# Attention and mixture-of-experts kernel: contexts turned in the maxima's buffer, side jobs spread, weighted sum moved ahead of two scores

**Profiler page.** One profiled execution on the slowest core, in us unless ns is written; L12 is line 12 of the kernel. 1 busy time (PEld: TensorE's weight loads), 2 busy tenths in 40 slices (PEclk: granted clock), 3 DMA queues, 4 the chain that ended last, 5 costly groups with the idle time before them and its releaser, 6 DMA issues. The chain is left out here.

```text
span 1194.7 us, 19230 instructions
## 1 busy us (share of the span) xinstructions
PE 1079.9 (90%) x6000; PEld 432.4 (36%) x6000; DVE 903.8 (76%) x1437; ACT 752.2 (63%) x1408; POOL 406.9 (34%) x475
## 2 busy tenths in 40 slices
PE   1589999999999999999999999983999999999998
PEld 0122222222222222222222222222666566666565
DVE  3797988988988979889889889803776776766762
ACT  1068888887888878888878878881434334334332
POOL 3322334223224223322232240001455554554554
PEclk9989999999999999999999999996999999999999
DMA  3942242351441432523413414000223223223231
GB/s 91 255 105 68 50 109 63 64 107 39 90 106 40 91 78 43 115 55 63 108 46 83 107 29 82 2 2 28 115 90 151 80 89 150 80 89 150 80 122 57
DMA packets 63283, 100.67 MB, mean 84 GB/s; under 512 B 9056, under 2 KB 52832, under 8 KB 61152
## 3 DMA queue, kind: packets, MB, share of 16 engines
q1 hardware_dynamic: 63200, 99.65, 31.3%
HBM read 69.47 MB, written 30.15 MB: 83 GB/s over the span
## 5 line engine op out<-in xcount | busy, mean ns | idle before, releaser
L473 DVE TENSOR_REDUCE neg_max<-max_ps 128x2 f32<-128x1024 f32 x512 | 599.9, 1219 | 57.3 <-PE max_ps L621 54.6
L570 ACT ACTIVATE probs<-ring_ps 128x512 f32<-128x512 f32 x1024 | 541.2, 604 | 120.3 <-PE ring_ps L634 120.1
L634 PE MATMUL ring_ps<-q_rows,k_rows 50*128 50x512 bf16 x1024 | 306.5, 386 | 24.5 <-ACT probs L570 11.4
L621 PE MATMUL max_ps<-k_rows,q_rows 48*128 48x512 bf16 x1024 | 258.2, 393 | 34.7 <-DMA k_rows<-k_scratch 17.2
L646 PE MATMUL pv_ps<-probs,v_ext 128*32 128x512 f32 x2048 | 274.6, 608 | 0.7 <-ACT probs L570 0.7
L795 POOL TENSOR_TENSOR gate_wgt<-gate_act,route_all 128x512 f32<-128x512 f32 x128 | 165.3, 1299 | 136.0 <-ACT gate_act L949 114.1
L634 PEld LDWEIGHTS ring_ps<-q_rows,k_rows 50*128 50x128 bf16 x1024 | 76.3, 93 | 365.3 <-ACT probs L570 273.5
L892 DVE TENSOR_TENSOR hidden<-up_ps,gate_wgt 128x512 f32<-128x512 f32 x128 | 88.2, 690 | 105.8 <-POOL gate_wgt L795 100.1
L949 ACT ACTIVATE gate_act<-gate_ps 128x512 f32<-128x512 f32 x128 | 76.7, 599 | 132.7 <-PE gate_ps L965 129.3
L972 PE MATMUL y_ps<-hidden,w_down 128*128 128x512 f32 x256 | 130.5, 592 | 0.5 <-DVE hidden L892 0.5
L406 POOL CAST max_split<-neg_max 128x32 bf16<-128x32 f32 x32 | 6.7, 209 | 286.7 <-DVE neg_max L473 286.7
(11 more groups left out here) (107 smaller groups left out, 1067.0 us busy)
## 6 DMA issues: line engine op xcount, KB each, us to landing
route_all<-route_scratch SPq DMA_DIRECT2D x16, 2048.0 KB, 7.0
q_scratch<-q_split SPq DMA_DIRECT2D x96, 128.0 KB, 2.4
k_scratch<-k_split SPq DMA_DIRECT2D x96, 128.0 KB, 2.4
q_rows<-q_scratch SPq DMA_DIRECT2D x64, 192.0 KB, 5.2
k_rows<-k_scratch SPq DMA_DIRECT2D x64, 192.0 KB, 6.1
xin<-n_L_attn_embeddings_dram SPq DMA_DIRECT2D x16, 256.0 KB, 2.8
out_dram<-out_sb SPq DMA_DIRECT2D x16, 256.0 KB, 2.4
w_gu<-_L_ffn_gate_up_proj_dram SPq DMA_DIRECT2D x1, 1024.0 KB, 23.7
```

Source lines behind the costliest of these rows:

```text
L473: nc.vector.reduce_max(neg_max[:, half, :, pair, t], max_ps[:, n % 2], AX.X, negate=True).then_inc(max_taken, 1)
L570: nc.scalar.activation(probs[:, u % 2, j], slot(("score", b, GH * u + j)), ACT.Exp, scale=SCALE).then_inc(probs_done, 1)
L621: last = nc.tensor.matmul(max_ps[:, n % 2, r], q_rows[b % 2][rows, half * HALF + pair, t * 128:(t + 1) * 128], k_rows[b % 2][rows, half * ...
L634: nc.tensor.matmul(slot(("score", b, GH * u + j)), k_rows[b % 2][rows, pair, t * 128:(t + 1) * 128], q_rows[b % 2][rows, pair, :], start=T ...
```

**Old kernel.**

| what | value |
|---|---|
| median of 3 runs | 1196.62 us (1195.88 to 1197.32) |
| profiled execution, and its span | 1196.46 us, 1194.7 us |
| busy share of the span: PE, DVE, ACT, POOL | 90%, 76%, 63%, 34% |
| busy in 300 to 400 us: PE, DVE, ACT | 96.31, 86.31, 81.70 us of 100 |
| first score for the maxima; first score for the exponentials | at 33.85 us; at 64.48 us |
| residual addition of the attention (line 423), 16 times | first at 125.2 us, last at 812.0 us, so 45.8 us per batch |

**Task.**

```python
q, k, v = split_heads(layernorm(x) @ w_qkv)          # 16 heads of 8
scores = einsum('bnqd,bnkd->bnqk', q, k) / sqrt(128)
ctx = einsum('bnqk,bnkd->bnqd', softmax(scores), v)
x = x + merge_heads(ctx)
h = layernorm(x)
routed = top2_normalised(softmax(h @ gate_w.T))      # weights of 8 experts
gate, up = split(einsum('th,ehq->teq', h, gate_up_proj))
y = einsum('teq,eqh->teh', silu(gate) * up, down_proj)
x = x + sum(y * routed, experts)
```

**Change tried.** The four turned contexts of a batch leave the ring and take a turn in the double buffer of the maxima, ahead of the two maxima of their unit, on TensorE and on VectorE. The remaining side jobs stand at other turns, none beside another. On TensorE the weighted sum goes ahead of the third score; it was between the third and the fourth. In the first batch VectorE splits the key (GpSimd did), ScalarE's queue writes its parts while the other queue writes those of the query, each part is written once it is there, and GpSimd clears the value tiles (VectorE did). In the steady state the parts are likewise written one by one.

```diff
-    T_STATS, T_X, T_Q, T_K, T_V = -LEAD - 15, -LEAD - 12, -LEAD - 10, -LEAD - 8, -4
+    T_STATS, T_X, T_Q, T_K, T_V = -LEAD - 20, -LEAD - 17, -LEAD - 13, -LEAD - 9, -LEAD - 4
...
-    T_TAKE, T_CTX = 4, 5
+    T_TAKE, T_CTX = 4, 6
...
+    pairs = []
+    for g in range(BEGIN, END):
+        pairs += [("ctx", b, grp) for b, grp in contexts(g)]
+        b, u = unit_at(g, -LEAD)
+        if b is not None:
+            pairs += [("max", b, 2 * u), ("max", b, 2 * u + 1)]
+    pair_at = {job: n for n, job in enumerate(pairs)}
...
+            def pair_of(job):
+                return pair_ps[:, pair_at[job] % 2]
+
+            def wait_pair(pe, job):
+
+                if pair_at[job] >= 2:
+                    pe.wait_ge(pair_taken, pair_at[job] - 1)
...
-                    sp.wait_ge(lo_done, b + 1)
-                    for n, j in enumerate(parts):
-                        sp.dma_start(scratch[b % 2, :, :, n].rearrange("r d p s -> (r d) (p s)"),
-                                     split[:, j]).then_inc(written, 16)
+                    for j in range(PARTS):
+                        sp.wait_ge(part_done[j], b + 1)
+                        for n in range(STACK // D):
+                            if parts[n] == j:
+                                sp.dma_start(scratch[b % 2, :, :, n].rearrange("r d p s -> (r d) (p s)"),
+                                             split[:, j]).then_inc(written, 16)
...
                     if g == T_Q:
...
+                        split_first(q_full, q_rest, q_split, q_taken, q_hi_done, q_rest_done, q_mid_done, q_lo_done)
+                    if g == T_K:
+                        split_first(k_full, k_rest, k_split, k_taken, k_hi_done, k_rest_done, k_mid_done, k_lo_done)
+                    for b, grp in contexts(g):
+                        normal_ctx(b, grp)
                     bm, um = unit_at(g, -LEAD)
                     if bm is not None:
                         take_max(bm, 2 * um)
-                    for grp in range(NG):
-                        b = batch_at(g, T_CTX + NT * grp)
-                        if b is not None:
-                            normal_ctx(b, grp)
-                    if bm is not None:
                         take_max(bm, 2 * um + 1)
...
+                    if g == T_PUT_K:
+
+                        for j, done in enumerate((k_hi_done, k_mid_done, k_lo_done)):
+                            act.wait_ge(done, 1)
+                            for n in range(STACK // D):
+                                if K_PARTS[n] == j:
+                                    nc.scalar.dma_start(k_scratch[0, :, :, n].rearrange("r d p s -> (r d) (p s)"),
+                                                        k_split[:, j]).then_inc(k_written, 16)
...
+                def turn_context(b, grp):
+
+                    pe.wait_ge(ctxT_done, NG * b + grp + 1)
+                    wait_pair(pe, ("ctx", b, grp))
+                    for t in range(NT):
+                        last = nc.tensor.transpose(pair_of(("ctx", b, grp))[:, 0, t * 128:(t + 1) * 128],
+                                                   ctxT[:, t * 128:(t + 1) * 128], ident[:])
+                    last.then_inc(pair_ready, 1)
...
                     if b is not None:
                         score(b, u, 0)
                         score(b, u, 1)
+                    for bc, grp in contexts(g):
+                        turn_context(bc, grp)
                     if bm is not None:
                         score_for_max(bm, 2 * um)
-                    if b is not None:
-                        score(b, u, 2)
                     if bw is not None:
                         weigh(bw, uw)
                     if b is not None:
+                        score(b, u, 2)
                         score(b, u, 3)
```

More of the change, by code:

```diff
@@ L126, in side_jobs, with contexts @@
                 found.append(("maxT", batch_at(g, T_MAXT[half]), half))
-        for grp in range(NG):
-            if batch_at(g, T_CTX + NT * grp) is not None:
-                found.append(("ctx", batch_at(g, T_CTX + NT * grp), grp))
-        return found
+        return found
+    def contexts(g):
+        return [(batch_at(g, T_CTX + NT * grp), grp) for grp in range(NG) if batch_at(g, T_CTX + NT * grp) is not None]
     ring = []
@@ L198, in attention_moe_kernel @@
             ctx_out = sb("ctx_out", [128, 2, NT, H], FP32, one)
-            max_ps = ps("max_ps", [128, 2, 2, S], FP32, one)
+            pair_ps = ps("pair_ps", [128, 2, 2, S], FP32, one)
             ring_ps = ps("ring_ps", [128, RING, S], FP32, one)
@@ L239, in attention_moe_kernel @@
             v_done = sem("v_done", one)
-            max_scored = sem("max_scored", one)
-            max_taken = sem("max_taken", one)
+            pair_ready = sem("pair_ready", one)
+            pair_taken = sem("pair_taken", one)
             max_hi_done = sem("max_hi_done", one)
@@ L251, in attention_moe_kernel @@
             ctxT_done = sem("ctxT_done", one)
-            ctx_ready = sem("ctx_ready", one)
             inv_done = sem("inv_done", one)
-            ctx_done = sem("ctx_done", one)
             x1_done = sem("x1_done", one)
@@ L277, in wait_slot @@
                     pe.wait_ge(v_done, b + 1)
-                elif kind == "maxT":
+                else:
                     pe.wait_ge(maxT_done, 2 * b + k + 1)
-                else:
-                    pe.wait_ge(ctx_done, NG * b + k + 1)
+            def pair_of(job):
[3 more added lines that the diff above has]
+                    pe.wait_ge(pair_taken, pair_at[job] - 1)
             @block.sync
@@ L288, in load_x, with put @@
                     sp.dma_start(xin[:, b % 2], x_v[b]).then_inc(xin_in[b % 2], 16)
-                def put(split, scratch, parts, lo_done, written, b):
+                def put(split, scratch, parts, part_done, written, b):
                     if b >= 2:
@@ L340, in _ @@
                     if b is not None:
-                        put(q_split, q_scratch, Q_PARTS, q_lo_done, q_written, b)
+                        put(q_split, q_scratch, Q_PARTS, (q_hi_done, q_mid_done, q_lo_done), q_written, b)
                     b = batch_at(g, T_PUT_K)
-                    if b is not None:
-                        put(k_split, k_scratch, K_PARTS, k_lo_done, k_written, b)
+                    if b is not None and b > 0:
+                        put(k_split, k_scratch, K_PARTS, (k_hi_done, k_mid_done, k_lo_done), k_written, b)
                     for half in range(2):
@@ L393, in _ @@
                         else:
+                            pool.wait_ge(xn_done, 1)
+                            for v in v_ext:
+                                last = nc.gpsimd.memset(v[:], 0.0)
+                            last.then_inc(v_zeroed, 1)
                             lay_ones(k_rows[0])
@@ L402, in _ @@
                         if b is not None:
-                            pool.wait_ge(max_taken, OPS * b + OPS // 2 * (half + 1))
+                            pool.wait_ge(pair_taken, pair_at["max", b, OPS // 2 * (half + 1) - 1] + 1)
                             if b > 0:
@@ L420, in _ @@
                             pool.wait_ge(x_all_in, 16)
-                        pool.wait_ge(ctx_done, NG * (b + 1))
+                        pool.wait_ge(pair_taken, pair_at["ctx", b, NG - 1] + 1)
                         here = x_all[:, b * S:(b + 1) * S]
@@ L451, in normal_ctx @@
                 def normal_ctx(b, grp):
[L453 to L456, removed]
+                    n = pair_at["ctx", b, grp]
+                    view = pair_of(("ctx", b, grp))[:, 0].rearrange("p (t j i) -> p t j i", t=NT, j=GH)
+                    dve.wait_ge(pair_ready, n + 1)
+                    dve.wait_ge(pair_taken, n)
                     nc.vector.reciprocal(inv_sum[:], view[:, :, :, D]).then_inc(inv_done, 1)
@@ L463, in normal_ctx @@
                         view[:, :, :, 0:D], inv_sum[:].unsqueeze(3).to_broadcast([128, NT, GH, D]),
-                        ALU.mult).then_inc(ctx_done, 1)
+                        ALU.mult).then_inc(pair_taken, 1)
                 def take_max(b, n):
-                    dve.wait_ge(max_scored, OPS * b + n + 1)
+                    dve.wait_ge(pair_ready, pair_at["max", b, n] + 1)
                     half, k = divmod(n, OPS // 2)
@@ L472, in take_max, with split_first @@
                         dve.wait_ge(max_split_done, 2 * (b - 1) + half + 1)
-                    nc.vector.reduce_max(neg_max[:, half, :, pair, t], max_ps[:, n % 2], AX.X,
-                                         negate=True).then_inc(max_taken, 1)
+                    nc.vector.reduce_max(neg_max[:, half, :, pair, t], pair_of(("max", b, n)), AX.X,
+                                         negate=True).then_inc(pair_taken, 1)
+                def split_first(full, rest, parts, taken, hi_done, rest_done, mid_done, lo_done):
+                    dve.wait_ge(taken, 1)
+                    nc.vector.tensor_copy(parts[:, 0], full[:]).then_inc(hi_done, 1)
```

(18 more changed lines are left out.)

**After the run.** Change in run time: +10.8%.

The kernel after takes 1325.29 us (median of 4 runs, 1321.94 to 1331.05) against 1196.58 us: a ratio of 1.1081 with a 95% interval of 1.1034 to 1.1128. The profiled execution took 1331.05 us and spans 1329.2 us.

A forecast was written before the change was run, and what follows sets the result against it. It took ordinary attention units to be bound by a TensorE-ScalarE loop, with VectorE about as long. 1196.6 + 45 (longer units) - 14 (contexts, side jobs) - 4 (start) gave about 1224 us, range 1190 to 1246 us.

The forecast's parts named there:

- the sum: Whole kernel: the predicted time added up as 1196.6 + 45 - 14 - 4, about 1224 us.
- the new place of the weighted sum: Attention stage, TensorE: weighted sum ahead of third score lengthens ordinary units; 45 us added.
- the contexts and side jobs: Attention stage: fewer VectorE waits for turned contexts, value job away from key job; 10 to 20 us back, 14 taken.
- the start: First batch: splitting the key on VectorE and writing from ScalarE's queue saves about 4 us.
- The loop of the weighted sum: Ordinary attention unit, TensorE and ScalarE: third score waits behind the weighted sum; about 0.15 to 0.2 us longer.
- 0.65 + 1.00 + 0.42 + 0.52 = 2.59 us: New ordinary unit: fourth exponential to sum, to third score, to its exponential, then one exponential spacing to the fourth.
- over 256 units that is 38 to 51 us: Attention stage: the 0.15 to 0.2 us growth of an ordinary unit, charged to all 256 units.
- the value job set apart from the key job: Attention stage, side jobs: spreading these two jobs gives perhaps 1 us per batch.
- the next maximum's score waits for the buffer: Attention units with contexts in the double buffer: this new wait lets a context unit shrink by only a little.
- The way to the other side: Attention stage: scores side by side, units at VectorE's 2.4 us, context waits and start gained: 1152 us; faster had chance 0.17.

**Why the prediction was wrong.**

It forecast a slower kernel, 1224 us with a range up to 1246 us; 1325.29 us were measured. The side was right, the size was not, because the largest cost was not in the sum. The sum had 45 us for the new place of the weighted sum, 14 us back for the contexts and side jobs, and 4 us back at the start; for transfers that change their order in the steady state it had nothing.

**The main cause, missing from the sum: the order of the transfers in one queue.** The new places of the side jobs put the writes of the key's parts, and four loads of rows behind them, one turn earlier, which is ahead of the turned maxima in the same queue. The maxima, 16 KB that the next batch's first scores wait for two turns later, then stand behind 768 KB of row loads that are first needed seven turns after their issue. TensorE waited for them 15 times, 82.2 us in all (0.3 us in the kernel before), and ran at a granted clock of 0.50 for some 3 us behind the wait that was looked at. With the key's writes and these loads queued one turn later and nothing else changed, the kernel took 1237.86 us: 87.4 us of the 128.7 us of loss. The prediction read the writes at the start of the kernel alone, and counted the moves of the side jobs as a gain of perhaps 1 us per batch; it did not ask which transfers swap places when one of them moves by a turn. It could have: the loop over the turns in the queue's program has the maxima first, the key's writes after them, and before the change both fell on the same turn. That 1237.86 us lies inside the forecast range is partly luck: there the loop cost less than forecast and the rest of the change gained nothing, and the two misses offset each other in part.

The Trainium skill, page "DMA: Bandwidth & Descriptors", section "Anatomy of one DMA — SWDGE (gpsimd) path", which is on transfers that GpSimd issues, says that the DMA engines do not wait on semaphores: a wait happens on the sequencer that issues. The rows of the queue of SyncE, another path, fit that: the maxima were ready at 438.93 us, and their store was issued at 441.54 us, after the wait for the key's writes (until 439.75 us) and the issue of the four loads. In that batch the late issue is 2.6 us and the slow landing 3.5 us (5.3 instead of 1.75 us); no run took the two apart.

**The loop of the weighted sum: right in the unit, too large in all.** The prediction said that the third score and the weighted sum wait for the same exponential, so that putting the sum first delays the third exponential, and that an ordinary unit grows from 2.4 to 0.65 + 1.00 + 0.42 + 0.52 = 2.59 us. The unit measured 2.61 us after, and 2.39 us with the sum put back between the two scores. The step "over 256 units that is 38 to 51 us" failed: the same move alone in the kernel before cost 26.8 us, and in the new arrangement, with the key's writes one turn later, 1237.86 - 1203.11 = 34.8 us. With the wait for the maxima in place it is worth 10.4 us. The units with side jobs did not grow by 0.2 us: with the sum moved in the kernel before, the nine units of a batch without a side job grew by 2.55 us in all, but the seven with one became 1.1 us shorter.

**The contexts and side jobs: a forecast gain that did not come.** The prediction counted 14 us back, from VectorE's waits for turned contexts and from the value job set apart from the key job. With the key's writes one turn later and the weighted sum back between the two scores, the rest of the change ended at 1203.11 us, 0.5% above the kernel before (interval 0.4% to 0.7%). VectorE's wait for contexts between 100 and 780 us did fall there, from 54.4 to 6.3 us, but its wait for the scores of the maxima rose from 32.5 to 78.4 us. The prediction named a reason and gave it too little weight: the next maximum's score waits for the buffer. In the trace of that kernel TensorE waits there for VectorE (0.75 us in one unit with a context), and the weighted sum stands behind it; the unit took 3.46 us, against 3.19 us in the kernel before. By the lengths of the units, the four contexts cost 0.7 us per batch, and key and value apart cost 0.4 us where 1 us of gain was forecast. These shares are read from the traces; no run took the contexts or a side job alone.

**The start: right.** About 4 us were forecast from splitting the key on VectorE and writing from a second queue; the first score for the maxima starts 4.9 us earlier (28.95 instead of 33.85 us). In the kernel after it is lost again at once: the first score for the exponentials waits 9.12 us for the maxima and starts at 66.78 instead of 64.48 us. In the kernel with the key's writes one turn later and the sum back between the scores, the first batch's residual addition is 3.7 us earlier than before (121.5 instead of 125.2 us).

**The way to the other side** was that the third and fourth score run side by side behind the sum and the units stay at VectorE's 2.4 us. The two scores do start together, at 419.01 us in one unit, but the unit takes 2.61 us, and ScalarE idles for 0.54 us in it, as the loop has it.

**What to carry to other kernels.**

When a change moves a job by a turn, list every queue that the job feeds, in the order of its program, before and after: a small transfer that is needed at once must not get behind a wait and large loads that are needed later. A loop through two engines gives the cost of an ordinary turn well, but only the turns that it bounds pay it, so count those. A wait that is taken from an engine gains nothing if the engine then waits at another place of the same loop, so ask what sets the length of the turn before counting a wait as time.

**What the runs showed of the hardware.**

The store of the turned maxima, 16 KB, landed 1.75 us after its issue with nothing large ahead of it, and 5.3 us after it behind four loads of 192 KB from the same queue. The Trainium skill, page "DMA: Bandwidth & Descriptors", section "Queues, rings and completion order", says that each DMA engine consumes the descriptors of a ring in order, and the rows fit that.

A wait of some 5 us cost TensorE more than the 5 us: the granted clock was 0.50 from 448.8 to 452.0 us behind it, and a weighted sum was busy there for 1.93 instead of 1.07 us. The two units around the wait took 12.3 us together, and 6.2 us with the key's writes one turn later. With that wait gone the granted clock was 1.00 in each 100 us from 200 to 600 us, where it had been 0.93 to 0.97. The mean over the whole execution tells less: it was 0.982 in the profile of the kernel before and 0.929 in that of the kernel after, but executions of the kernel before lie between 0.965 and 0.984 at times that differ by 0.2%.
